# An attention layer and a mixture of experts in one kernel: six token classes instead of three in the order of the expert slots, two instead of four token tiles summed on TensorE, and the last two router tiles sooner

### What does this kernel compute?

```python
k, v, r = x @ Wk.T, x @ Wv.T, sigmoid(x @ Wr.T)      # x: 8 x 2048 x 1024
kv = k * v
state, wkv_t = decay * state + kv_t, state + exp(time_first) * kv_t   # scan over tokens
x = layernorm(x + (r * wkv) @ Wo.T)
logits = x @ W_router.T + b_router                    # 8 experts
w, idx = top_k(softmax(logits), 2)
y[t] = sum over the 2 experts e of token t:  w[t, e] * (x[t] @ W_experts[e].T + b_experts[e])
out = layernorm(x + y)
```

### What was edited?

The classes become tiles 0-3, 4-7, 8-9, 10-11, 12-13 and 14-15, complete after 16, 23, 27, 31, 35 and 39 slots. Tiles 12 and 13 are combined on VectorE as well, and TensorE sums only 14 and 15, whose rows are now loaded into a gather buffer and a combine buffer. `slots0` and `slots1` take the place of `slots`: whole slots by rounding instead of comparison with thresholds, three limits instead of one for tiles 0 to 7, four instead of two for the others, and a `move` that keeps the first 9 slots to full ones of tiles 0 to 7. Biases start at slot 11 instead of 9, `gates_of` runs at slot 10 instead of 23, and the transposes and router products of tiles 14 and 15 come two to four weight steps sooner within the slots j = 0 and 1. The final activations of a pair of tiles are spread over two slots. Declarations and re-indexing are left out below.

```diff
-TC = 12
+TC = 14
...
-ATILES = 23
-CTILES = 31
-HI = ((0, ATILES), (EARLY, NT - EARLY))
+CUTS = (4, 8, 10, 12, 14, 16)
+NA = CUTS.index(TA) + 1
+NB = len(CUTS) - NA
+SA, SB = 8 * (NA + 2), 8 * NB
+READY = {0: 16, 4: 23, 8: 27, 10: 31, 12: 35}
+HI = ((0, READY[4]), (EARLY, NT - EARLY))
...
-ORDER = (13, 12, 14, 15)
+ORDER = (14, 15)
 KEPT = (37, 38)
-FINALS = {27: 0, 29: 2, 32: 4, 34: 6}
+FINALS = {20: (0, 0), 21: (0, 1), 23: (2, 0), 24: (2, 1), 27: (4, 0), 28: (4, 1), 30: (6, 0), 31: (6, 1),
+          32: (8, 0), 33: (8, 1), 35: (10, 0), 36: (10, 1)}
...
             for i in range(3):
                 g.wait_ge(d_ys[i], 16 * len(range(i, KEPT[0], 3)))
-            for i in ORDER:
-                g.dma_start(out=W[i - TC][:, 0:2048], in_=rows(i)).then_inc(d_gt[i - TC], 16)
+            g.wait_ge(pe_tr, NT)
+            for k in range(2):
+                g.dma_start(out=gplace(TC, k), in_=rows(TC)[:, k * 1024:(k + 1) * 1024]).then_inc(d_gt[0], 16)
+            g.wait_ge(z_done, 12)
+            g.dma_start(out=gb[2][:, :], in_=rows(TC + 1)).then_inc(d_gt[1], 16)
...
+                cuts = (CUTS[:NA], CUTS[NA:])[grp]
+                own = [c - (0, TA)[grp] for c in cuts]
+                t.matmul(psR[:, o + n:o + n + 8 * len(own)], sum_q[:],
+                         bass.AP(incb, own[0] - 1, [[8 * TA, 128], [own[1] - own[0], len(own)], [nt, 8]]),
...
                 for dc in range(DC):
+                    if dc == 2 and j == 0:
+                        otr(14)
                     if dc == 6 and j == 0:
-                        otr(14)
-                    if dc == 2 and j == 1:
                         ort(14)
+                    if dc == 0 and j == 1:
                         otr(15)
-                    if dc == 6 and j == 1:
+                    if dc == 4 and j == 1:
                         ort(15)
-                    if dc == 2 and j == 3:
+                    if dc == 0 and j == 3:
                         rank(1)
...
                 t.wait_ge(gs_done, 1)
-                t.wait_ge(bia_done, TC)
+                t.wait_ge(inv_ev, 2)
...
                 if i == TC:
-                    t.wait_ge(gs_done, 2)
-                elif i == TC + 1:
+                    t.wait_ge(bia_done, TC)
+                else:
                     t.wait_ge(xsT_ev, NT)
-                else:
-                    t.wait_ge(yb_ev, NT - 3 + i - TC)
...
@@ -671,14 +671,14 @@
                 fmm(j, expert(j) if j else first)
                 if j + 2 < NT:
                     turn(j + 2)
-                if j in (8, 17):
-                    gtr((j - 8) // 9)
-                if 9 <= j < 17:
-                    bias(j - 9)
-                if 18 <= j < 18 + TC - 8:
-                    bias(j - 10)
-                if j == 23:
+                if j in (8, 19):
+                    gtr((j - 8) // 11)
+                if j == 10:
                     gates_of()
+                if 11 <= j < 19:
+                    bias(j - 11)
+                if 20 <= j < 20 + TC - 8:
+                    bias(j - 12)
...
+                step(ts(o, i, (127.0 if up else -127.0) / 256, ALU.add, MAGIC, ALU.add))
+                step(ts(o, o, -MAGIC, ALU.add))
+
+            def slots0(part):
+                nt, et, te_, per_tile, per_exp = views(0)
                 n = nt * 8
...
+                    v.wait_ge(rk_ev, 1)
+                    v.tensor_copy(out=cntA[:], in_=rcc[:, n + 8:n + 16])
+                    whole(ceT[:, 0:16], rcc[:, n:n + 16], True)
+                    whole(cut[:, 8:16], rcc[:, n + 8:n + 16], False)
+                    step(tt(cut[:, 0:8], ceT[:, 0:8], cut[:, 8:16], ALU.min))
+                    v.tensor_copy(out=segs[:, 0:8], in_=cut[:, 0:8])
+                    tt(segs[:, 8:16], cut[:, 8:16], cut[:, 0:8], ALU.subtract)
+                    step(tt(segs[:, 16:24], ceT[:, 0:8], cut[:, 0:8], ALU.subtract))
+                    step(tt(cut[:, 16:24], cut[:, 8:16], segs[:, 16:24], ALU.add))
+                    step(tt(segs[:, 24:32], ceT[:, 8:16], cut[:, 16:24], ALU.subtract))
+                    step(v.tensor_tensor_scan(out=cend[:, 0:32], data0=one32[:], data1=segs[:, 0:32],
...
+                    step(tt(cbeg[:, 0:32], cend[:, 0:32], segs[:, 0:32], ALU.subtract))
+                if part == 1:
+
+                    base = segs[:, SA:SA + 32]
+                    v.tensor_copy(out=base[:, 0:8], in_=cbeg[:, 0:8])
+                    step(tt(base[:, 8:32], cbeg[:, 8:32], cut, ALU.subtract))
+                    step(tt(jump, base[:, 8:32], base[:, 0:24], ALU.subtract))
+                    step(tt(offs[:, 0:8], segs[:, 16:24], jump[:, 16:24], ALU.mult))
+                    tt(offs[:, 0:8], base[:, 24:32], offs[:, 0:8], ALU.subtract)
                     step(tt(et(rca), rk, per_exp(cbeg), ALU.add))
-                    step(tt(rca[:, 0:n], rca[:, 0:n], rcb[:, 0:n], ALU.add))
-                    pairs(grp, rca)
-                if grp:
-                    two = bass.AP(cntA, 0, [[NE, 128], [0, 2], [1, 8]])
-                    step(tt(cntT[:].rearrange("p (c e) -> p c e", c=2),
-                            rcc[:, n:n + 16].rearrange("p (c e) -> p c e", c=2), two, ALU.add))
-                    step(tt(cmpA[:, :].rearrange("p (e k) -> p e k", e=16),
-                            bass.AP(cntT, 0, [[2 * NE, 128], [1, 16], [0, 16]]),
-                            bass.AP(kthr, 16, [[32, 128], [0, 16], [1, 16]]), ALU.is_ge))
-                    step(v.reduce_sum(out=ceT[:, 8:24], in_=cmpA[:, :].rearrange("p (e k) -> p e k", e=16), axis=AX.X))
-                    step(tt(segs[:, 16:32], ceT[:, 8:24], ceT[:, 0:16], ALU.subtract))
-                    step(v.tensor_tensor_scan(out=cend[:, 16:32], data0=one16[:], data1=segs[:, 16:32],
-                                              initial=cend[:, 15:16], op0=ALU.mult, op1=ALU.add))
-                    step(tt(cbeg[:, 16:32], cend[:, 16:32], segs[:, 16:32], ALU.subtract))
-                    step(tt(offs[:, 8:24], cbeg[:, 16:32], ceT[:, 0:16], ALU.subtract))
-                    step(tt(delt[:], offs[:, 8:24], offs[:, 0:16], ALU.subtract))
-                    step(tt(rk, rk, per_exp(cntA), ALU.add))
-
-                    def by_limit(buf):
-                        return bass.AP(buf, 0, [[buf.shape[1], 128], [8, 2], [1, 8], [0, nt]])
-
-                    past = rcd[:, 0:2 * n].rearrange("p (c e t) -> p c e t", c=2, e=8)
-                    step(tt(past, bass.AP(rcc, 0, [[16 * TA, 128], [0, 2], [nt, 8], [1, nt]]), by_limit(ceT), ALU.is_ge))
-                    step(tt(past, past, by_limit(delt), ALU.mult))
-                    step(tt(et(rca), rk, per_exp(offs), ALU.add))
-                    step(tt(rcd[:, 0:n], rcd[:, 0:n], rcd[:, n:2 * n], ALU.add))
-                    step(tt(rca[:, 0:n], rca[:, 0:n], rcd[:, 0:n], ALU.add))
-                    pairs(grp, rca)
+                    for k in range(3):
+                        step(tt(et(rcb), rk, per_exp(cbeg, SA + k * 8), ALU.is_ge))
+                        step(tt(et(rcb), et(rcb), per_exp(cend, SA + k * 8), ALU.mult))
+                        step(tt(rca[:, 0:n], rca[:, 0:n], rcb[:, 0:n], ALU.add))
+                if part == 2:
+
+                    full, part1 = cend[:, 15:16], cend[:, 23:24]
+                    tt(move[:, 0:1], part1, full, ALU.subtract)
+                    ts(move[:, 1:2], part1, -1.0, ALU.mult, float(EARLY), ALU.add)
+                    ts(move[:, 2:3], full, -float(EARLY), ALU.add)
+                    ts(move[:, 3:4], full, -1.0, ALU.mult, float(EARLY), ALU.add)
+                    step(ts(move[:, 5:6], part1, 1.0, ALU.add))
+                    step(ts(move[:, 4:5], move[:, 0:1], 1.0 + EARLY, ALU.add))
+                    own = pairs(0, rca)
+                    one_, two, three = (rcb[:, k * 16:(k + 1) * 16] for k in range(3))
+
+                    def line(b):
+                        return b.rearrange("p (k t) -> p k t", k=2)
+
+                    ts(line(one_), own, float(EARLY), ALU.is_ge, move[:, 0:1], ALU.mult)
+                    ts(line(two), own, full, ALU.is_ge, move[:, 1:2], ALU.mult)
+                    step(ts(line(three), own, part1, ALU.is_ge, move[:, 2:3], ALU.mult))
+                    step(tt(one_, one_, two, ALU.add))
+                    step(tt(one_, one_, three, ALU.add))
+                    step(tt(own, own, line(one_), ALU.add))
...
+            def slots1():
+                nt, et, te_, per_tile, per_exp = views(1)
+                n = nt * 8
+                rk = et(rcc)
+                v.wait_ge(rk_ev, 2)
+                step(tt(cntT[:].rearrange("p (c e) -> p c e", c=NB),
...
+                whole(ceT[:, 16:16 + SB], cntT[:], True)
+                step(tt(segs[:, SA:SA + SB], ceT[:, 16:16 + SB], ceT[:, 8:8 + SB], ALU.subtract))
+                step(v.tensor_tensor_scan(out=cend[:, SA:SA + SB], data0=one32[:, 0:SB], data1=segs[:, SA:SA + SB],
```

(182 more changed lines are left out.)

46 lines of the change are left out of this document (7 added, 39 removed).

### Where does the old version spend its time?

One profiled execution on the slowest core, in us unless ns is written; L12 is line 12 of the kernel. 1 busy time (PEld: TensorE's weight loads), 2 busy tenths in 40 slices (PEclk: granted clock), 3 DMA queues, 4 the chain that ended last, 5 costly groups with the idle time before them and its releaser, 6 DMA issues.

```text
span 458.5 us, 9080 instructions; the slowest of 8 cores (446.7 to 458.5 us)
## 1 busy us (share of the span) xinstructions
PE 424.3 (93%) x2581; PEld 219.5 (48%) x2581; DVE 264.8 (58%) x565; ACT 243.4 (53%) x389; POOL 145.9 (32%) x204
## 2 busy tenths in 40 slices
PE   8679999999999999999999699879999999999990
PEld 3235555555555555555554454434444455545430
DVE  0237767767768676677884624722231314999973
ACT  1135454455436665665547763435445454778676
POOL 8993000000051010111325115254444445475110
PEclk9889999999999999999999999999999999999996
DMA  7999999999299996976899889143334238797777
GB/s 86 160 154 170 169 157 155 188 163 165 48 141 214 209 199 165 172 111 90 125 155 216 217 279 244 69 139 111 122 104 121 93 120 245 213 311 226 250 251 299
DMA packets 33628, 78.23 MB, mean 171 GB/s; under 512 B 5412, under 2 KB 7460, under 8 KB 33584
## 3 DMA queue, kind: packets, MB, share of 16 engines
q0 software_dynamic: 23424, 48.29, 57.9%
q1 hardware_dynamic: 10160, 29.38, 20.1%
HBM read 85.80 MB, written 24.38 MB: 240 GB/s over the span
## 4 chain that ended last, share of the span: by engine, by line
PE 56%; DVE 16%; DMA 9%; ACT 7%; issue 6%; another core or an unknown queue 3%; POOL 2%; DVEq 0%; ACTq 0%; POOLq 0%; SPq 0%
PE psP L400 32%; PE pr L526 12%; PE psY L423 8%; DMA W<-xh 5%; DVE z L980 2%; DVE bns L739 2%; DVE z L978 2%; DMA xr<-xt 2%; DVE bns L740 2%; PE psX L488 2%; DVE X L980 1%; DMA gb<-y_d 1%; DVE X L978 1%; ACT X L1150 1%
## 5 line engine op out<-in xcount | busy, mean ns | idle before, releaser
L400 PE MATMUL psP<-W 128*128 128x384 bf16 (+1 forms) x960 | 172.5, 340 | 7.3 <-DMA W<-xh 6.5
L526 PE MATMUL pr<-W,xsT 128*128 x624 | 144.5, 382 | 5.8 <-issue 4.1
L400 PEld LDWEIGHTS psP<-W 128*128 128x128 bf16 x960 | 93.3, 98 | 81.9 <-issue 13.5
L526 PEld LDWEIGHTS pr<-W,xsT 128*128 128x128 bf16 x624 | 59.3, 98 | 77.7 <-issue 16.7
L285 POOL DMA_DIRECT2D W<-we x64 | 34.4, 687 | 178.8 <-PE psP L400 178.6
L1179 ACT CAST yb<-pr 128x1024 bf16<-128x1024 f32 x39 | 39.4, 1010 | 70.1 <-PE pr L526 45.8
L1130 ACT ACTIVATE th<-psP 128x384 f32<-128x384 f32 (+1 forms) x40 | 20.4, 510 | 88.4 <-PE psP L400 88.4
L314 POOL DMA_INDIRECT y_d<-yb,ri x37 | 41.5, 1121 | 77.0 <-ACT yb L1179 58.4
L305 POOL DMA_INDIRECT xg<-x_d,gi x39 | 41.4, 1061 | 31.0 <-PE psX L488 14.5
L1173 ACT COPY xsT<-psX 128x1024 bf16<-128x1024 bf16 x39 | 39.6, 1016 | 7.4 <-remote 6.1
L423 PE MATMUL psY<-wob,X 128*128 128x512 bf16 x176 | 39.8, 379 | 0.0
(11 more groups left out here) (217 smaller groups left out, 390.9 us busy)
## 6 DMA issues: line engine op xcount, KB each, us to landing
W<-we POOLq DMA_DIRECT2D x64, 256.0 KB, 20.0
xr<-xt SPq DMA_DIRECT2D x16, 512.0 KB, 9.7
W<-wp POOLq DMA_DIRECT2D x24, 256.0 KB, 29.7
x_d<-X SPq DMA_DIRECT2D x16, 256.0 KB, 7.4
gb<-y_d SPq DMA_DIRECT2D x8, 512.0 KB
out<-z SPq DMA_DIRECT2D x7, 512.0 KB, 7.1
W<-xh POOLq DMA_DIRECT2D x16, 192.0 KB, 38.5
out<-X SPq DMA_DIRECT2D x5, 512.0 KB, 5.9
```

Source lines behind the costliest of these rows:

```text
L400: ins = t.matmul(psP[n % 4][:, 0:CHUNKS[c][1] * 128], wcol(ec, kind, dc), xcol(c, dc), start=(dc == 0), stop=(dc == DC - 1))
L526: ins = t.matmul(ps[:, h * 512:(h + 1) * 512], xsT[j % NX][:, dc * 128:(dc + 1) * 128], W[dc][:, bass.ds(col + 512 if h else col, 512)], s ...
```

### How fast was the old version?

| what | value |
|---|---|
| measured, median of 3 runs | 454.68 us (451.98 to 455.9) |
| profiled execution | 460.06 us |
| its span, slowest core (core 7) | 458.5 us (cores from 446.7) |
| PE busy | 424.3 us, 93% |
| DVE busy | 264.8 us, 58% |
| ACT busy | 243.4 us, 53% |
| POOL busy | 145.9 us, 32% |

### Did it help?

The kernel now needs 1.9% more time.

The changed kernel took 463.59 us (median of 4 runs, 462.34 to 464.56) against 455.29 us of the kernel before (4 runs). The ratio is 1.0192, with a 95% interval of 1.0129 to 1.0254: slower by about 8.7 us, between 6 and 12. The profiled execution of the changed kernel took 464.56 us, near its median, and that of before 460.06 us, some 5 us above its own, so that the two traces differ by only 4.5 us in the span of the slowest core (463.0 against 458.5 us). In some executions the cores of one die show a lower granted clock and the kernel takes some per cent longer; ratios and means over runs leave those executions out.

The account below looks back on a forecast made before the run. The prediction took VectorE, not TensorE, to bound the end of the kernel. From 454.7 us it took 6 us off for the shorter tail and added 3 us of costs: about 451 us, range 445 to 457.5.

Parts of the forecast that it names:

- The mechanism of the gain: End of the kernel: combines start after 16 slots, VectorE works ahead, two tiles instead of four end it; 6 us less.
- the longer routing: New `slots0`, tiles 0 to 7: some 16 more dependent VectorE steps, 5 us, of which 1 to 2 us stay.
- the blocked biases: Slot loop: TensorE's biases wait shortly behind VectorE's combines 0 to 3, about 1 us.
- its three costs: Set against the shorter tail: two more biases about 1 us, biases waiting behind combines about 1 us, routing 1 to 2 us.
- strongest way to a slower kernel: Routing's 5 us reach the slot loop undiminished, biases waiting behind combines cost 4 us more: about 458 us; slower by over 1%: 0.14.
- the supposed absorption: Ahead of the slot loop: later waits for expert weights and first gathers swallow most of routing's 5 us, leaving 1 to 2.

### Why was the prediction wrong?

The forecast was 451 us, with 445 to 457.5 as its range; measured were 463.6 us against 455.3 us of before, a ratio of 1.0192 (1.0129 to 1.0254). The mechanism of the gain held; what failed are two terms of the sum on the other side, both of them waits of TensorE for VectorE: 1 to 2 us for the longer routing, which cost some 5 to 5.5 us, and 1 us for the blocked biases, which cost 5.6 to 6.7 us. The sum itself was rounded down too: its three costs are 3 to 4 us, which gives 451.7 to 452.7 us and not 451.

**The main cause.** The change shortens the end of the kernel and makes TensorE, which is busy for 92% of the span, wait for VectorE in two stretches. One is the routing of tiles 0 to 7 between the units of the first stage, where VectorE got 6 us more to do; the other is the bias of tile 9 in the slot loop, which TensorE may only compute when VectorE has taken that of tile 8, and that now stood behind three combines (a combine is VectorE's sum of a tile's two rows). Taking the second out (VectorE takes the biases between the combines) brought the changed kernel from 1.0192 to 1.0044 of before, 6.7 us. Leaving out 4.7 us of VectorE's work in the first stage brought it to 1.0071, 5.5 us. With both it was at 0.9928. They are of about equal weight, and together they outweigh the 6.4 us won behind the slots. (The difference of two ratios has an interval of some 0.7 points, 3 us, to either side; in the mean of the cores over all runs the two steps are 5.7 and about 5 us.)

**Where the time was won: right but for the start.** The forecast was that combines start after 16 slots, that VectorE runs ahead and then waits for the rows of tiles 12 and 13, and that the tail is 6 us shorter with two tiles to sum on TensorE instead of four. VectorE waited 6.10 us for tile 12, and from the start of the last slot product to the end it was 16.0 us in the mean of the cores, 22.4 before: 6.4 us won. VectorE had been the bound of the end in the kernel before, where its twelve combines ran to 442.7 us with one gap of 0.39 us. The first combine was forecast for 353 us and came at 359.46 us, which did not matter at the end, as VectorE caught up and waited, but did at the biases.

**The routing: seen, and priced wrongly.** The forecast had 5 us of additional steps on VectorE, but supposed that later waits for expert weights and gathers would swallow most, with 1 to 2 us left. VectorE's stretch from the copy of the counts that the routing starts with to the last of the four `kv` behind it took 19.7 us (212.93 to 232.67) and now takes 25.8 us (213.39 to 239.16), 6.0 us more on every core. From there to the first slot product it was 28.8 us and is 28.3 us in the mean of the cores: 0.5 us was swallowed. From the start of one unit's `kv` to the next it was 3.23 us before (221.75 to 224.98) and 6.88 us after (224.59 to 231.47), the part behind that unit alone. TensorE waited 1.27 and 2.81 us for `kv`, and the products behind the second wait ran at a lower clock on seven of eight cores, up to 1.7 us more. The first slot product started 5.0 us later in the mean of the cores. The kernel before with 17 idle steps in the same places had much the same waits (0.88 and 2.85 us) and took 5.1 us more (ratio 1.0112, 1.0076 to 1.0148; 5.5 us in the mean of the cores). The wait for expert weights that was to swallow the delay was 1.64 us on core 7 of the kernel before, and only four of the eight cores had one at that product, 0.93 to 1.64 us: that was the most that it could hide. What else stood ahead of the slot loop, the last output projections, their norms and the gathers, hangs on the units itself and moved with them, as the 0.5 us shows. A wait can only hide a delay if what it waits for does not depend on the delayed work.

```profile
262.25 4.23 PE L526 MATMUL pr<-W,xsT 128*128 x12 [1.64 <-DMA W<-we]
```

That is the first slot product of core 7 of the kernel before; on core 3 of the changed kernel it is this, with no wait for weights left:

```profile
267.32 1.87 PE L528 MATMUL pr<-W,xsT 128*128 x4 [0.74 <-issue]
```

The page "VectorE: DVE Perf Modes" of the Trainium skill, section on the TRN2 errata, says that an operation from SBUF pays a fixed cost per instruction beside its elements. The trace agrees in kind: steps of 64 elements to a partition start every 0.33 us (221.42, 221.75), and steps of 8 or 16 elements every 0.28 us (214.09, 214.37). By these rows the number of dependent steps was the right measure of this cost.

**The biases: seen, and priced at a fifth.** The forecast had "a short wait, about 1 us". In the trace TensorE waited 3.60 us for VectorE at the bias of tile 9, then 0.37 us to issue, and the 16 products of the slot behind it took 5.28 us instead of 3.63 us: 5.6 us. The wait can be reckoned from durations that the kernel before has too. VectorE takes all of the biases of tiles 0 to 7 ahead of the first combine, and these now come two slots later, so that combine 0 starts at 359.46 us, with no wait for its rows. From the start of the taking of tile 7 to the end of that of tile 8, with three combines between them, it is 16.5 us, 358.26 to 374.71; on TensorE, from the bias of tile 7 until it is ready for that of tile 9, three slots later, it is 13.7 us, 357.55 to 371.25. The difference of 2.8 us and 0.9 us for the two handings are the wait. The forecast let combine 0 start with its rows, at 353 us: three combines of 4.65 us are then over at 367 us, ahead of TensorE's bias of tile 9, and so it saw only a short wait.

**The clock: not foreseen.** Of the 5.6 us at the bias, 1.65 us are TensorE's clock. Granted in the stretch behind the wait (columns: window; length, busy time and count of TensorE; granted clock; DMA share; GB/s), core 3 of the changed kernel:

```profile
371.20:374.80 3.60, 0.06 (x1) 1.00 0.62 227
375.81:379.50 3.69, 3.69 (x10) 0.54 0.43 137
379.50:381.00 1.50, 1.50 (x10) 1.00 0.00 0
```

After 3.6 us of idling the products ran at 0.54 of full speed, about the lower of the two levels (1.2 GHz), and then at full speed (2.4 GHz) again. The page "TensorE: Matmul & The Clock Gate" of the Trainium skill, section "What's actually happening", has a clock gate with two states, 1.2 GHz for an idle engine and 2.4 GHz for a busy one; the 0.54 and 1.00 of the rows behind the wait agree with two such levels, while the idle stretch itself is still at 1.00. The lower clock is worth 1.65 us here (5.28 us less 3.63), beside the wait itself.

**The sooner turns: rightly left out of the sum.** The kernel before with only the sooner turns and router products took 0.9993 of its time (0.9944 to 1.0042).

**What stays open.** The slot loop is 7.2 to 7.6 us longer than in the kernels with the loop of before. The blocked biases are 5.6 us of it and two more biases 1.3 us; no run takes the rest of some 0.5 us apart.

**The other side was named.** The forecast's strongest way to a slower kernel was that the routing's 5 us pass undiminished and the biases cost 4 us more, 458 us. Both halves of it happened: the routing cost some 5 to 5.5 us and the blocked biases 5.6 to 6.7 us. Still 463.6 us lie 5.6 us beyond it. TensorE's lower clock behind both waits, 1.65 us at the bias and up to 1.7 us in the first stage, was in neither of its terms and is a part of that; what the rest is remains open. The chance of 0.14 for a kernel slower by over 1% rested on the supposed absorption, which no row showed.

### What carries over to other kernels?

Work moved to an engine with half its span idle is free only where that engine is idle: look at the stretch, and at whether the bound engine's next operand comes from it. Before you let a later wait absorb a delay, check that the thing waited for does not itself follow from the delayed work. When two engines hand a PSUM tile to and fro, long work between two short takings stops the other engine for the difference: interleave them, and compare the time between two handings on the one (13.7 us for three slots here) with what the other does in between (16.5 us for three combines and two takings).

### What did the runs show of the hardware?

A wait of 2.8 us lowered TensorE's clock on most cores, not on all, and one of 1.73 us on none. After the 2.81 us wait for `kv` in the changed kernel, the timeline's group of 16 products of 384 columns took 4.06 to 4.44 us on seven of the eight cores, and 2.76 us on one, core 2, that runs the same instructions behind the same wait:

```profile
228.42 2.76 PE L402 MATMUL psP<-W 128*128 128x384 bf16 x16 [2.81 <-DVE kv L706]
```

In the first 2.7 us of this group the granted clock was 1.00 on core 2 and 0.55 on core 3. Behind the 2.85 us wait of the kernel before with 17 idle steps the group took 4.09 to 4.44 us on 13 of 16 cores (two profiled runs) and 2.76 us on three. With the wait down to 1.73 us, in the changed kernel with the shortened first stage, it took 2.76 us on all eight. A wait that grew by 1.1 us so cost up to 1.7 us beside itself. At the bias the 16 products behind the 3.60 us wait took 4.89 to 6.31 us on the six cores whose rows show all 16, against 3.63 us without a wait.
